# q's and k's scratch rows written in the order of the attention stacks, in a four-layer sandwich kernel

### Which function is being tuned?

```python
def _L0_attn_ref(X, Wq, bq, Wk, bk, Wv, bv, Wo, bo):
    ...
    scale = jnp.asarray(1.0 / np.sqrt(np.sqrt(d_head)), X.dtype)
    Q = (X @ Wq.T + bq).reshape(B, S, H, d_head) * scale
    K = (X @ Wk.T + bk).reshape(B, S, H, d_head) * scale
    V = (X @ Wv.T + bv).reshape(B, S, H, d_head)
    scores = jnp.einsum('bqhd,bkhd->bhqk', Q, K)
    causal = jnp.tril(jnp.ones((S, S), bool))
    scores = jnp.where(causal[None, None], scores, -jnp.inf)
    attn = jax.nn.softmax(scores.astype(jnp.float32), axis=-1).astype(X.dtype)
    out = jnp.einsum('bhqk,bkhd->bqhd', attn, V).reshape(B, S, D)
    return out @ Wo.T + bo
```

### Which lines change?

Scratch rows in stack order.

The scratch now holds, for each head, three blocks of 16 rows for q and three for k, in the order of the stacks. The high part of a block is stored twice, the low part once: three stores a block instead of two. A group's stacks are loaded with four DMAs of 48 rows, instead of eight of 32 and 16 rows. `q_st` and `k_st` become two views of one tile at the same addresses. The waits count the new numbers of transfers; the waits of ACT and POOL on `qk_stored` change in the same way (not shown).

```diff
@@ -121,7 +121,7 @@
         rstd_o = sb(whole, "rstd_o", [P, TC], F32)
         mv_x = sb(whole, "mv_x", [P, TC, 2], F32)
         rstd_x = sb(whole, "rstd_x", [P, TC], F32)
-        scratch = nc.dram_tensor("qk_scratch", [HEADS, 4 * DH, TOK], F16, kind="Internal")
+        scratch = nc.dram_tensor("qk_scratch", [HEADS, 2, 3 * DH, TOK], F16, kind="Internal")
         den_scr = nc.dram_tensor("den_scratch", [NQUADS, QUAD, S], F32, kind="Internal")
         rec_scr = nc.dram_tensor("rec_scratch", [NQUADS, QUAD, S], F32, kind="Internal")
 
...
@@ -173,12 +173,10 @@
 
 
 
-        LOADS = (((0, slice(0, 2 * DH)), (2 * DH, slice(0, DH))),
-                 ((0, slice(2 * DH, 3 * DH)), (DH, slice(2 * DH, 4 * DH))))
         QK_ROWS, ROWS = 3 * DH, 3 * DH + 2
         HALF = P // 2
-        stacks_of = {i: (sb(life, f"q_st{i}", [P, 2, S], F16), sb(life, f"k_st{i}", [P, 2, S], F16)) for i in (0, 2, 1)}
-        q_st, k_st = ([stacks_of[i][n] for i in range(NST)] for n in range(2))
+        stacks_of = {i: sb(life, f"qk_st{i}", [P, 2, 2, S], F16) for i in (0, 2, 1)}
+        q_st, k_st = ([stacks_of[i][:, n] for i in range(NST)] for n in range(2))
         v_aug = sb(life, "v_aug", [P, NT, HEADS * VW + 32 - VW], F32)
         behind = sb(life, "behind", [P, 4, P + HALF], BF16)
         pick = sb(life, "pick", [P, P + HALF], BF16)
...
@@ -523,18 +521,16 @@
                     m = g * QUAD * DH // P
                     if i % NQ == m * P // (QUAD * DH):
                         for c in range(CB * b, CB * (b + 1)):
-                            sp.wait_ge(qk_stored[c][m], 16 * 4)
+                            sp.wait_ge(qk_stored[c][m], 16 * 6)
                     if i >= NST:
                         sp.wait_ge(scores_made, 2 * NU * (i - NST + 1))
                     if i < NST:
                         sp.wait_ge(stack_rows, i + 1)
-                    rows = scratch[g * QUAD:(g + 1) * QUAD, :, b * S:(b + 1) * S].rearrange("(p f) r t -> f r p t", f=2)
+                    rows = scratch[g * QUAD:(g + 1) * QUAD, :, :, b * S:(b + 1) * S].rearrange("(p f) w r t -> w f r p t", f=2)
                     for w in which:
-                        for r, part in LOADS[w]:
-                            for f in range(2):
-                                at, n = f * HALF + r, part.stop - part.start
-                                sp.dma_start((q_st, k_st)[w][i % NST][at:at + n], rows[f, part])\
-                                    .then_inc(stacks_in[i % NST], 16)
+                        for f in range(2):
+                            sp.dma_start((q_st, k_st)[w][i % NST][f * HALF:f * HALF + QK_ROWS], rows[w, f])\
+                                .then_inc(stacks_in[i % NST], 16)
 
                 def max_rows(i):
                     sp.wait_ge(max_split, i + 1)
...
@@ -577,11 +573,13 @@
 
                     for u in blocks:
                         m = u // 2
-                        heads = scratch[m * P // DH:(m + 1) * P // DH, :, c * CH:(c + 1) * CH]
-                        for a, made in ((2 * (u % 2), qk_hi), (2 * (u % 2) + 1, qk_lo)):
+                        w = u % 2
+                        heads = scratch[m * P // DH:(m + 1) * P // DH, w, :, c * CH:(c + 1) * CH]
+
+                        for made, a, blocks in ((qk_hi, 2 * w, (0, 2 - w)), (qk_lo, 2 * w + 1, (1 + w,))):
                             sp.wait_ge(made, 4 * c + u + 1)
-                            sp.dma_start(heads[:, a * DH:(a + 1) * DH, :], qk16[:, c % 2, a, m, :]).then_inc(qk_stored[c][m], 16)
-
+                            for n in blocks:
+                                sp.dma_start(heads[:, n * DH:(n + 1) * DH, :], qk16[:, c % 2, a, m, :]).then_inc(qk_stored[c][m], 16)
 
                 for c in range(NC):
                     load_x(c)
...
@@ -749,7 +747,7 @@
 
                     pair, kind = PAIRS[n // 2]
                     if n == 0:
-                        pe.wait_ge(stacks_in[i % NST], 16 * 8 * (i // NST + 1))
+                        pe.wait_ge(stacks_in[i % NST], 16 * 4 * (i // NST + 1))
                         if i == 0:
                             pe.wait_ge(masks_made, 4)
                         else:
...
@@ -1041,7 +1039,7 @@
                                              bias=bqk16[:, 2 * a + m:2 * a + m + 1], scale=QS / (XS * WS)).then_inc(qk_t32, 1)
                         act.wait_ge(qk_t32, n + 1)
                         if c >= 2:
-                            act.wait_ge(qk_stored[c - 2][m], 16 * 4)
+                            act.wait_ge(qk_stored[c - 2][m], 16 * 6)
                         nc.scalar.activation(qk16[:, c % 2, 2 * a, m, :], t32[:, n % 2, :], ACT.Copy).then_inc(qk_hi, 1)
                         if u == 0 and c + 1 < NC:
                             high(c + 1)
```

More of the change, by code:

```diff
@@ L1063, in _ @@
                     for m in range(KC):
-                        act.wait_ge(qk_stored[c][m], 16 * 4)
+                        act.wait_ge(qk_stored[c][m], 16 * 6)
                 copied = 0
@@ L1201, in _ @@
                         if c >= 2:
-                            pool.wait_ge(qk_stored[c - 2][m], 16 * 4)
+                            pool.wait_ge(qk_stored[c - 2][m], 16 * 6)
                         nc.gpsimd.tensor_tensor(qk16[:, c % 2, 2 * a + 1, m, :], t32[:, n % 2, :], qk16[:, c % 2, 2 * a, m, :],
```

### What did one profiled run look like?

The page is one execution under the profiler, slowest core; times in us unless marked ns, Lnnn a source line. Parts: engine busy times, 40 slices in busy tenths (PEclk is TensorE's granted clock), DMA queues, the critical chain, the costliest instruction groups (busy, mean ns, idle before and its releaser), DMA issues.

```text
span 514.2 us, 9211 instructions
## 1 busy us (share of the span) xinstructions
PE 438.4 (85%) x3418; PEld 211.4 (41%) x3418; DVE 390.1 (76%) x798; ACT 305.9 (59%) x461; POOL 244.3 (48%) x336
## 2 busy tenths in 40 slices
PE   1799858888888888888789969999899979689995
PEld 1463312222222222222132526746466444347674
DVE  4958987898989898889924385869955978876665
ACT  2377736686868686778567433264543536676562
POOL 5854727214242414142552382585572132398884
PEclk9999968999999999899898999999999989899999
DMA  8946500021313140401111210000000000000112
GB/s 281 302 143 177 169 19 0 3 67 43 94 37 97 33 106 25 114 17 33 36 24 43 66 21 1 0 2 1 1 1 0 1 1 1 1 1 1 42 38 86
DMA packets 23772, 27.35 MB, mean 53 GB/s; under 512 B 7312, under 2 KB 18576, under 8 KB 23728
## 3 DMA queue, kind: packets, MB, share of 16 engines
q1 hardware_dynamic: 22624, 25.85, 17.7%
q10 hardware_dynamic: 1104, 0.92, 0.6%
HBM read 17.97 MB, written 6.55 MB: 48 GB/s over the span
## 4 chain that ended last, share of the span: by engine, by line
PE 47%; DVE 27%; POOL 8%; ACT 8%; issue 5%; DMA 3%; SPq 1%; ACTq 0%; DVEq 0%; POOLq 0%
DVE parts L1362 15%; PE ps L668 13%; PE ps L825 10%; PE ps L779 7%; PE ps L724 7%; ACT probs L1078 6%; PE ps L804 4%; POOL h_lo L1135 3%; PE ps L686 2%; DVE xn L1317 2%; DVE stats_o L160 1%; PE ps L870 1%; POOL rstd_o L1095 1%; POOL rstd_x L1095 1%; DMA x<-in_x 1%
## 5 line engine op out<-in xcount | busy, mean ns | idle before, releaser
L1362 DVE TENSOR_REDUCE parts<-ps 128x4 f32<-128x512 f32 x288 | 179.8, 683 | 21.6 <-PE ps L779 19.7
L1078 ACT ACTIVATE probs<-ps 128x1024 f32<-128x1024 f32 (+1 forms) x192 | 143.9, 814 | 50.7 <-PE ps L804 50.2
L1244 POOL TENSOR_SCALAR_AFFINE_SELECT probs<-probs 128x512 f32<-128x512 f32 x64 | 42.7, 667 | 125.5 <-ACT probs L1078 125.5
L825 PE MATMUL ps<-probs,v_aug 128*32 128x512 f32 (+3 forms) x768 | 85.4, 518 | 2.2 <-POOL probs L1244 1.0
L1135 POOL TENSOR_TENSOR h_lo<-h,h_hi 128x512 f16<-128x512 f32 x64 | 74.6, 1193 | 14.0 <-ACT h_hi L466 10.6
L779 PE MATMUL ps<-k_st,q_st 48*128 48x128 f16 (+2 forms) x640 | 58.2, 269 | 21.2 <-DVE parts L1362 19.8
L804 PE MATMUL ps<-q_st,k_st 50*128 50x512 f16 (+3 forms) x384 | 54.7, 342 | 7.9 <-ACT probs L1078 6.4
L779 PEld LDWEIGHTS ps<-k_st,q_st 48*128 48x128 f16 x640 | 25.0, 96 | 68.9 <-DVE parts L1362 47.3
L949 ACT ACTIVATE act_out<-ps,sg_sb 128x512 f32<-128x512 f32 x32 | 22.0, 687 | 43.0 <-PE ps L668 43.0
L1352 DVE SCALAR_TENSOR_TENSOR h<-ps,su_sb,act_out 128x512 f32<-128x512 f32 x32 | 23.7, 743 | 23.1 <-ACT act_out L949 23.1
L804 PEld LDWEIGHTS ps<-q_st,k_st 50*128 50x128 f16 x384 | 15.0, 95 | 56.3 <-ACT probs L1078 42.5
(11 more groups left out here) (158 smaller groups left out, 838.6 us busy)
## 6 DMA issues: line engine op xcount, KB each, us to landing
qk_scratch<-qk SPq DMA_DIRECT2D x32, 128.0 KB
rec_b<-rec_scratch SPq DMA_DIRECT2D x32, 128.0 KB, 2.7
x<-in_x SPq DMA_DIRECT2D x4, 512.0 KB, 7.7
q_st<-qk_scratch SPq DMA_DIRECT2D x16, 128.0 KB, 2.8
k_st<-qk_scratch SPq DMA_DIRECT2D x16, 128.0 KB, 2.5
attn<-o_sb SPq DMA_DIRECT2D x32, 64.0 KB, 2.3
out_x<-x SPq DMA_DIRECT2D x3, 512.0 KB, 2.9
w12f<-in_w1t SPq DMA_DIRECT2D x1, 1024.0 KB, 11.8
```

Of the source, the lines that this page charges most:

```text
L825: last = nc.tensor.matmul(ps_o[32 * h:32 * h + 32, at:at + w], v_aug[:, tile, VW * head:VW * head + 32], probs[:, n % 3, h, 0:w], start=j ...
L1078: nc.scalar.activation(probs[:, n % 3, 2 * pair:2 * pair + 2, 0:w], ps_s[:, pair, :, 0:w], ACT.Exp, scale=0.25 / (QS * QS)).then_inc(exp_d ...
L1244: nc.gpsimd.affine_select(out=tri, in_=tri, compare_op=ALU.is_ge, fill=0.0, base=0, pattern=[[0, QUAD], [1, P]], channel_multiplier=-1).th ...
L1362: nc.vector.tensor_reduce(dst, src, axis=AX_X, op=ALU.max).then_inc(max_read, 1)
```

### How fast was the old version?

| what | value |
|---|---|
| time, median of 3 runs | 515.48 us (513.98 to 516.55) |
| the profiled execution's own time; its span | 515.92 us; 514.2 us |
| granted TensorE clock, mean | 0.965 of full speed |
| busy: PE, DVE, ACT, POOL | 438.4 (85%), 390.1 (76%), 305.9 (59%), 244.3 (48%) us |
| chain that ended last: PE, DVE, DMA, SPq | 47%, 27%, 3%, 1% |
| PE idle before L779 (pieces), all groups | 21.2 us, of it 19.8 until DVE's maxima (L1362) |
| PE idle before L804 (scores), all groups | 7.9 us, of it 6.4 until ACT's exponentials (L1078) |
| issue of one store to / one load from the scratch on SP, median | 566 ns / 424 to 427 ns |
| scratch stores; loads (issues) | 32; 64 |
| SP's DMA queue q1: share of 16 engines' span | 17.7% |

### Did it help?

The kernel now needs 1.1% more time.

The changed kernel takes 521.14 us (median of 4 runs, 518.37 to 522.03) against 514.91 us before (median of 4 runs): ratio 1.011, 95% interval 1.0073 to 1.0148, or 3.8 to 7.6 us slower. The ratios in this document are taken over all runs and can differ from the ratio of the medians, which here is 1.012. The profiled execution took 518.37 us (span 516.6 us, mean granted clock 0.964), the fastest of the four.

What follows compares the result with a forecast made beforehand. The prediction took the path to run from a chunk 1 store through SP's loads to group 0's first matmul, then along DVE's maxima. Sum: 515.48 less 0.3 to 0.6 us, 515.1 us; range 513.0 to 517.2 us.

Steps and rivals of the forecast that it cites:

- the added stores fit into free time of the queue: SP's queue: four more stores in chunk 2 cost 2.4 us, about what earlier loads give back; chunk 3 has room for four.
- where to look: First 75 us: only group 0's first pieces wait for the scratch, 0.6 us; gain at most that, probably 0.3 us.
- the last store of a block hardly moves: SP's stores: the high part's second copy goes out while POOL still makes the low part; no size given.
- sixteen more stores of the whole stage against twelve fewer loads: SP's queue: sixteen stores added at 0.57 to 0.6 us of issue each, twelve loads fewer at 0.45 in the same stretch.
- four issues instead of eight bring the last landing 1.8 us forward: Group 0's loads: four issues take about 1.8 us, not 1.75 + 1.82; last landing near 40 us instead of 41.8.
- The way to the slow side: SP's queue falls behind, last store lands late, ACT holds first group's maxima: up to 4 us, 519 us; slower over 0.5%: 0.09.

### Why was the prediction wrong?

**The main cause of the loss is the third store of each block, in the queue ahead of the first group's loads.** The kernel before, with only that store added and its eight loads a group kept, took 520.84 us, 1.0111 times its time; the change itself gives 1.011 (521.14 us). The prediction had forecast 515.1 us, 513.0 to 517.2, as it held that the added stores fit into free time of the queue. With only the four loads of 48 rows and two stores a block, the time was 516.8 us, 1.0012 times that of before (0.9986 to 1.0038).

**Right: where to look.** The prediction said that the first 75 us decide, at one wait: PE's for the first group's stacks. It does decide there: the wait grew from 0.6 to 4.7 us, the first pieces came 3.27 us late (45.11 for 41.84), and the shift, 4.42 us at the first transfer of maxima, was still 4.27 us at 303 us.

**Wrong: "the last store of a block hardly moves".** This is the step that failed. The second copy of the high part was thought to slip in while POOL makes the low part. For one block that may do; but six blocks lie ahead of the loads, and from 25.12 us on the last 16 of their 18 stores leave in one row, 0.6 to 0.7 us apart. The low part that the loads need was ready at 32.61 and was issued at 34.64 us. The prediction set sixteen more stores of the whole stage against twelve fewer loads, and counted free time in chunk 3 (10.06 us for eight stores). But ahead of the first loads there are six stores more and not one load fewer. The sum of the free time there would have misled too: the twelve stores took 14.40 us before, but 4.3 us of the free time (20.64 to 24.90) lay ahead of the first block's low part, and only some 2 us behind it, for five more stores of 0.6 us. Slack has to be counted up to the transfer that someone waits for, not over the whole stage.

**Wrong: only issue was counted.** The store that the loads wait for also landed later, 4.10 us after its issue instead of 2.79, as the stores flowed at an even 175 to 192 GB/s, read as what the DMA engines took of rows of 1 KB here. With the third store cut to 16 rows the loads began 1.59 us late instead of 2.90 and the time was 516.49 us, ratio 1.0034. So of the delay of 2.90 us some 1.6 stay with an eighth of the extra bytes, most of it issue, and 1.3 go with the bytes.

**Wrong: four issues instead of eight bring the last landing 1.8 us forward.** The issue was indeed shorter, but the 768 KB of a group's stacks came in no sooner: 5.87 us from first issue to last landing with eight loads, 5.83 with four and only two stores a block, 6.25 in the changed kernel. The prediction took the landing time of the last of eight loads (2.68 us) for that of the last of four; it was 4.50 us with two stores a block and 4.92 in the changed kernel. The DMA engines had room with eight loads (mean share 0.52); with four it was 0.75, at times 1.00, and the stores behind the loads went out earlier into the same engines. That these stores used up the gain is likely, not shown. The Trainium skill, page "DMA: Bandwidth & Descriptors", section "Bandwidth", gives, from DMAs issued by GpSimd, the rule that larger transfers run nearer to the peak. Here, with DMAs issued by SP, loads of 192 KB instead of 64 and 128 KB landed no sooner (5.83 and 5.87 us).

**Not foreseen: the clock.** Before, PE was busy up to the first pieces; now it idled 4.2 us ahead of them, and the granted clock fell to 0.50 (1.2 GHz) at 46 to 48 us. With PE kept busy by spare matmuls through the same wait, the clock stayed at 1.00, and the stretch from the first pieces to the maxima's transfer took 28.14 instead of 28.97 us (27.82 before); that kernel took 517.98 us, 1.005 times that of before. So the low clock cost 0.83 us there, on top of the late start. The Trainium skill, page "TensorE: Matmul & The Clock Gate", section "Part 1: The HAM clock gate", describes the low clock as the default that activity releases; the trace agrees: 0.50 after 4.2 us of idle time, 1.00 without it.

**The way to the slow side was the right queue at the wrong place.** The prediction saw the queue falling behind only at the last store of the stage, which holds the maxima. In the changed kernel that store was not last on the chain. With the kernel before and only a third store a block it was: that store landed at 75.07 us and ACT's scaling waited for it until 75.25 us, where the changed kernel scaled at 72.39. So the four loads did shorten the queue later on; in the changed kernel that is not where the loss arose.

**Open:** the shift in the trace is 4.4 us at the maxima, the profiled executions differ by 2.45 us (518.37 and 515.92), and the medians by 6.2 us (interval 3.8 to 7.6). The shift is not carried unchanged either: with the third store of 16 rows 1.38 us at the maxima had become 0.41 us at the last gather. The mean granted clock of the changed kernel's runs differed (0.964 to 0.959), and in the profiled pair the clock behind 300 us happened to favour the changed kernel. Whether the late start also brings on more half-clock stretches later, or whether these fall by chance, the runs do not tell.

### What carries over to other kernels?

When a layout saves load issues at the price of more stores, cost the stores up to the first load that must wait for them: issue on the queue, bytes on the DMA engines, landing of the last one. Compare the added issues with the free time of that stretch alone, and with no saving that comes later. Fewer and larger loads did not bring their data in sooner here; look first at what the queue sends right behind them, as it moves forward too. A wait that PE newly has can cost more than its length, as the clock may come back low.

### What did the runs show of the hardware?

- Stores of 128 rows of 1 KB, issued back to back from one queue, flowed at 175 to 192 GB/s in the changed kernel (183 to 191 with the third store alone) with a DMA share of only 0.51 to 0.55: the share does not show this limit, the even GB/s does.
- A store of 16 rows still took SP about 0.47 us to issue, against 0.57 for 128 rows: the price of a store on the queue is mostly per issue.
- A PE wait of 4.2 us, and one of 3.0 us in the kernel with the third store alone, was followed by a granted clock of 0.50; one of 2.1 us, with the small third store, was not (1.00 from 42 to 50 us).
